# Splitting a tile's memory projection into three runs on TensorE

## The edit

The memory projection is called three times a step. The first two calls do three of the eight (feature block, tap) pairs each, nine matmuls; the third does the last two pairs, six matmuls, and stands between quarter 2 and the transposes. The order of the 24 matmuls within the accumulation is the same, and so are the waits; the signal that the projection is ready is given by the last matmul of the third run.

```diff
-                def project_memory(m, half):
+                def project_memory(m, third):
...
-                    if half == 0:
+                    if third == 0:
...
-                    cb, total = half, CB * TAPS * 3
-                    i = half * (total // 2)
-                    for j in range(TAPS):
+                    total = CB * TAPS * 3
+                    i = third * 9
+                    for b in (range(0, 3), range(3, 6), range(6, 8))[third]:
+                        cb, j = divmod(b, TAPS)
...
-                    if half == 1:
+                    if third == 2:
                         ins.then_inc(mem_ready, 1)
...
                     project_out(n - 3)
                     project_memory(n + 6, 1)
                     sums(n, 2)
+                    project_memory(n + 6, 2)
                     transposes(n)
                     weights_sum(n)
                     sums(n, 3)
```

## What the kernel has to compute

```python
z = x @ W_in
z_mem = conv(z[..., :DIM_K + DIM_DECAY], conv_k)      # causal, 4 taps, per channel
k_val, s_raw = z_mem[..., :256], z_mem[..., -32:]
q_re, q_im = ...                                      # from the rest of z
p_w = exp(clip(score_scale * s_raw, -20, 20) + log_tw)
phi = k_val[..., None] * theta
num_re = cumsum(p_w * cos(phi), axis=1)
num_im = cumsum(p_w * sin(phi), axis=1)
den = cumsum(p_w, axis=1)
...                                                   # (num / den) times q, summed; silu
return y @ W_out
```

## Where the time went without the edit

| | |
|---|---|
| median of three runs | 1262.28 us (1260.92 to 1268.27) |
| profiled execution | 1271.11 us, its span 1269.1 us |
| TensorE matmul busy | 1014.2 us, 80% of the span |
| VectorE busy | 917.3 us, 72% |
| ScalarE busy | 721.6 us, 57% |
| GpSimd busy | 772.8 us, 61% |
| stretch 540 to 630 us of the attention: TensorE, VectorE, ScalarE, GpSimd busy | 81.69, 84.76, 74.15, 75.09 us of 90 |

### Profiler output for the unedited kernel

The page is one execution under the profiler, slowest core; times in us unless marked ns, Lnnn a source line. Parts: engine busy times, 40 slices in busy tenths (PEclk is TensorE's granted clock), DMA queues, the critical chain, the costliest instruction groups (busy, mean ns, idle before and its releaser), DMA issues. The chain is left out here.

```text
span 1269.1 us, 20682 instructions
## 1 busy us (share of the span) xinstructions
PE 1014.2 (80%) x5784; PEld 802.4 (63%) x5784; DVE 917.3 (72%) x1786; ACT 721.6 (57%) x1299; POOL 772.8 (61%) x661
## 2 busy tenths in 40 slices
PE   0068987999870789989999899988658997999981
PEld 0047877999860655556655566543347886999961
DVE  5955775666487169898989999999855675666565
ACT  0234533555662387787878787778433543555653
POOL 3726641455574288978888797989325651545564
PEclk9999997999995989999999999999967997999995
DMA  9282224444262000000000000000073223444266
GB/s 319 67 350 91 97 84 110 142 135 143 88 188 82 3 4 1 4 2 5 4 2 4 2 4 2 2 2 2 1 301 132 83 74 115 147 142 135 97 202 217
DMA packets 78954, 113.68 MB, mean 90 GB/s; under 512 B 17664, under 2 KB 66560, under 8 KB 76928
## 3 DMA queue, kind: packets, MB, share of 16 engines
q1 hardware_dynamic: 63696, 74.05, 18.3%
q0 software_dynamic: 13056, 35.80, 7.9%
q10 hardware_dynamic: 2096, 2.52, 0.6%
HBM read 58.50 MB, written 52.84 MB: 88 GB/s over the span
## 5 line engine op out<-in xcount | busy, mean ns | idle before, releaser
L1738 POOL TENSOR_TENSOR at_feat<-at_feat,at_p 128x1024 f32<-128x1024 f32 x132 | 250.9, 1905 | 57.3 <-DVE at_p L1681 34.3
L1334 PE MATMUL at_psS<-at_feat,at_tri 128*128 128x512 f32 x528 | 248.7, 597 | 10.6 <-DVE at_prod L1600 8.6
L1600 DVE TENSOR_TENSOR at_prod<-at_psS,at_qs 128x1024 f32<-128x1024 f32 x132 | 160.4, 1215 | 28.6 <-PE at_psS L1334 28.4
L1616 DVE TENSOR_REDUCE at_y<-at_prod 128x64 f32<-128x1024 f32 x132 | 159.7, 1210 | 0.2
L1334 PEld LDWEIGHTS at_psS<-at_feat,at_tri 128*128 128x128 f32 x528 | 94.5, 190 | 90.3 <-issue 87.5
L1748 POOL TENSOR_TENSOR at_turns<-at_kvs,theta_turns 128x1024 f32<-128x1024 f32 x66 | 130.3, 1975 | 10.0 <-ACT at_kvs L1487 10.0
L1156 POOL DMA_INDIRECT slots_y<-f1wide,f1index x72 | 69.0, 959 | 93.6 <-ACT f1wide L806 53.1
L1156 POOL DMA_INDIRECT slots_y<-f2wide,f2index x72 | 69.7, 968 | 92.4 <-ACT f2wide L806 53.4
L1356 PE MATMUL at_psW<-wchi,at_xh 128*128 128x288 f32 x264 | 88.7, 336 | 39.7 <-ACT at_qs L1449 37.0
L1456 ACT ACTIVATE at_psA<-at_turns 128x512 f32<-128x512 f32 x132 | 78.9, 598 | 56.5 <-DVE at_turns L1608 55.2
L1148 POOL DMA_INDIRECT slots_x<-f2wide,f2slot x64 | 63.6, 994 | 59.9 <-DVE f2slot L928 26.5
(11 more groups left out here) (410 smaller groups left out, 3042.9 us busy)
## 6 DMA issues: line engine op xcount, KB each, us to landing
f1wide<-slots_x SPq DMA_DIRECT2D x72, 129.0 KB, 2.1
f2wide<-slots_x SPq DMA_DIRECT2D x72, 129.0 KB, 2.1
x_all<-in_x SPq DMA_DIRECT2D x8, 512.0 KB, 12.8
f1y_low<-slots_y SPq DMA_DIRECT2D x16, 256.0 KB, 3.1
f1wide<-slots_y SPq DMA_DIRECT2D x16, 256.0 KB, 3.3
f2y_low<-slots_y SPq DMA_DIRECT2D x16, 256.0 KB, 4.1
f2wide<-slots_y SPq DMA_DIRECT2D x16, 256.0 KB, 4.8
out_x<-x_all SPq DMA_DIRECT2D x8, 512.0 KB, 5.4
```

Of the source, the lines that this page charges most:

```text
L1334: ins = pe.matmul(psS[j % 2][:, i * GN:(i + 1) * GN], tri1[:, :], feat[n % 2][:, j * PCOLS + i * GN:j * PCOLS + (i + 1) * GN], start=True, ...
L1600: v.tensor_tensor(shape(prod[j][:, :]), shape(psS[j % 2][:, :]), q.unsqueeze(2).to_broadcast([P, 2, REP, HM]), ALU.mult).then_inc(prod_don ...
L1616: v.tensor_reduce(y[n % 2][:, j * HM:(j + 1) * HM], prod[j][:, :].rearrange("p (c g m) -> p g c m", c=2, m=M), AX.XY, ALU.add).then_inc(su ...
L1738: g.tensor_tensor(f, f, w, ALU.mult).then_inc(v_ready, 1)
```

## A guess before measuring

No engine alone was taken as the limit, but a loop through TensorE, VectorE and ScalarE. Terms 0.1 + 0.1 + 0.4 + 0.2 = 0.8 us per four steps, eight times, about 6 us, gave 1256 us, between 1244 and 1265 us.

## On the chip

The kernel needs nearly the same time, 0.44% less.

Over 20 runs of each kernel the median went from 1264.52 us to 1259.68 us. The ratio is 0.9956, with a 95% interval of 0.994 to 0.9971: a small gain, about 5.6 us on the 1262.28 us of the first table.

A forecast was written before the change was run, and what follows sets the result against it.

The forecast's parts named there:

- Sums that come earlier: TensorE in the attention: fewer memory matmuls ahead end quarter 1 0.4 us and quarter 2 0.8 us earlier after the gap.
- Steps with transposes: Two of four step kinds: VectorE's subtraction still waits for ScalarE's copy of the transposes, so only 0.1 us each is won.
- Steps without transposes: The other two step kinds: VectorE waits only 0.58 and 0.27 us for sums, so they gain 0.4 and 0.2 us.
- The two small terms for the transposing steps: The 0.1 us each forecast for the two kinds of step with transposes.
- The factor eight: Attention loop: the 0.8 us forecast for four steps was taken eight times, about 6 us.
- The slower way: Memory ready behind quarter 2 delays ScalarE's copy; 0.9 us in eight steps gives 1269 us; slower by over 1%: chance 0.06.
- The larger gain: TensorE's gap closes by 0.8 us in most of 33 steps: about 1240 us; faster by over 1%: chance 0.25.

## Afterwards

### Why the prediction was right

The forecast was 1256 us from 1262.28 us, 6 us less; measured were 1259.68 us against 1264.52 us, a ratio of 0.9956, or 5.6 us on 1262.28 us. The steps of the attention come in four kinds in turn: two with transposes of tokens, one that makes the logarithms of the weights, one that normalises tokens. The main cause is that the change shortens the two kinds of step without transposes by 0.40 and 0.29 us, because VectorE got its sums earlier there. In the two kinds with transposes it leaves nearly nothing (+0.02 and -0.08 us), because there VectorE's next instruction still stands behind the transposes, and these behind all 24 memory matmuls and quarter 2. In all 0.75 us of the 57.46 us of four steps went.

Point by point:

- **Sums that come earlier.** The forecast took 0.14 us for a matmul, so 0.4 us for quarter 1 and 0.8 us for quarter 2. The third product came 0.77 us earlier after the gap of TensorE than before. This was right.
- **Steps with transposes.** The forecast let them keep 0.1 us each, although their sums come 0.8 us earlier. That the reason is right is shown in two ways. With the transposes put ahead of the third run, these steps fell to 13.07 and 13.67 us from 13.79 and 14.41 us, the other two kinds stayed, and the kernel took 1249.0 us against 1265.93 us of the kernel before. And steps 24 and 25, which stand in the same places of the four but have no transposes left to do, became shorter by 0.64 and 0.67 us with the change as it is. With runs of six, six and twelve the sums came earlier still and the steps with transposes did not move by more than 0.01 us; the wait went over to the subtraction of what ScalarE copies from the transposes, 1.43 us in place of 0.64 us.
- **VectorE's place in line.** The fraction that follows that subtraction in VectorE's program started 2.48 us after the product with the change, and 1.14 us after it when the two were swapped; the swap took 0.59 and 0.28 us from the steps with transposes and gave 0.32 us back in the step behind them. The Trainium skill's page "PSUM — Partial Sum Buffer", section "Engine vs sequencer instructions", says that the queues of ScalarE, VectorE and GpSimd are strict FIFO. For VectorE this trace agrees: the fraction stood behind the waiting subtraction.
- **Steps without transposes.** The forecast gave 0.4 and 0.2 us, as VectorE waited only 0.58 and 0.27 us for sums there; measured were 0.40 and 0.29 us. The second, the normalising step, is now VectorE's own work without a pause: four times product, fraction and reduction (2.85 or 2.86 us each time, 11.42 us together), 0.33 us for the output's addition and 1.20 us for the denominators make 12.95 us, the measured length. With the first run alone shortened, to nine and fifteen, the normalising step did not move and the one with the logarithms became shorter by 0.18 us; so most of the gain comes from what was moved behind quarter 2.
- **Mis-sized.** The two small terms for the transposing steps were too large by 0.14 us together, and that of the normalising step was 0.09 us too small; the errors happened to cancel in the sum, 0.8 against 0.75 us. The factor eight was too simple as well: the last six of the 33 steps have no memory matmuls left and cannot gain by the change, while steps 24 to 26 gained 0.64, 0.67 and 0.40 us, more than the forecast's 0.1, 0.1 and 0.4 us. That the total came out at the forecast 6 us owes something to luck.
- **The slower way.** The forecast feared that the memory, ready only behind quarter 2, would hold up ScalarE in the one kind of step where nothing else delays it. That is the normalising step: its last memory matmul started 1.7 us later than before (5.97 against 4.25 us after the first product), and ScalarE's copy of the memory waited 0.60 us where it had not waited. It cost this step nothing that shows: VectorE went through it without a pause.
- **The larger gain.** If TensorE's gap had closed by 0.8 us in most of the 33 steps, the kernel would have come near 1240 us. The gap's total fell only from 37.0 to 32.2 us with the change, and to 24.4 us when the transposes were moved too: it is ScalarE's copy of the queries that ends it, and ScalarE waits for VectorE.

The Trainium skill's page "Perfetto Trace Analysis", section "Optimization Strategy", advises to look for the gaps of the most contended engine and for what blocks it there. In this attention VectorE was busy for 84.76 of 90 us. But its gaps for sums closed by more than half (28.4 to 12.7 us) while the time fell by 5 to 7 us, since the next instruction in line had a gap waiting that did not show before.

### What to carry to other kernels

When a result is made to come earlier, look at the reader's next instruction in line: what that one waits for sets what the step keeps. Take the gain kind of step by kind of step as the smaller of how much earlier the result comes and how long the reader waits for it, and follow the chain past the reader once more. Work that is put behind a deadline on an in-order engine should also stand behind whatever else is due there; here matmuls whose later end cost nothing were put ahead of transposes that VectorE was waiting for, and 0.72 to 0.74 us a step were lost by it.

### What the runs showed that was not expected

- Removing the transposes' delay of 0.80 us shortened each step with transposes by 0.72 to 0.74 us, a little more than the 0.64 us that VectorE waited for the copy there: the product's own wait for sums did not grow (0.51 us with the change, 0.50 us without the delay), and ScalarE's next rounding came 0.7 us earlier as well. Where the last 0.1 us comes from stays open.
- A step that VectorE fills is steady to 0.01 us whatever stands around it: the normalising step took 12.94 to 12.95 us in five of the kernels.
- ScalarE's waits for the memory rose to 17.4 us in 24 with the transposes ahead, from 9.5 us in two before, in the fastest kernel of all: the length of an engine's waits does not tell by itself what they cost.
